# Attention heads in two 64-row halves of the matmul array, with three banks for the maxima and two for the scores

## The diff under test

Each head's rows now fit one half of the array: heads 0 to 7 sit at rows 0 to 55, heads 8 to 15 at rows 64 to 119, with 54 rows in a maxima product and 56 in a scores product. One step "heads" issues a head's two maxima products and another head's two scores products in turn, and the two heads lie in different halves. The scores run seven places behind in the order, with three PSUM banks for the maxima, two for the scores, and four stack buffers of half the size. The negated maxima are cut into two bf16 parts by VectorE before they are turned, TensorE turns them by a bf16 product, and ScalarE copies the result. The other steps have new places in the tick, and the output of a unit comes a tick later. In the parts left out, some warm-up products and clears at the start are fewer, one layer's weights are loaded in permuted pieces, and the front of the expert layers has buffers of its own, so that two clears of "across" fall away.

```diff
 PART_SLOTS = (((0, 1, 3), (1, 2, 3)), ((3, 1, 2), (0, 4, 2)), ((5, 1, 1), (2, 1, 1)))
 ROW_REL = ROWS_QK
-ROWS_MAX = 96
-ROW_M = 96
-ROWS_ALL = 98
+ROWS_MAX = ROWS_QK + 6
+ROW_M = ROWS_MAX
+ROWS_ALL = ROW_M + 2
+HALF = 64
+HH = H // 2
 PAIRS = NQUAD // 2
 SLOT = 16
 VW = 2 * SLOT
 VCOLS = SLOT + H * VW
-STACKS = 3
+STACKS = 4
 VBUFS = 4
-SBANKS = 3
+SBANKS = 2
+MBANKS = 3
...
-SCORES_LAG = 6
+SCORES_LAG = 7
...
 TICK = (
     (0, "negm", -1, 0),
     (0, "read_negm", -1, 0),
-    (1, "norm", 2, 0),
-    (2, "pv", -2, 2),
-    (3, "xnt", 2, 0),
+    (0, "norm", 2, 0),
+    (1, "pv", -2, 1),
+    (2, "ont", -3, 0),
+    (2, "read_ont", -3, 0),
+    (2, "weights", 0, 0),
     (3, "load", 1, 0),
-    (5, "read_xnt", 2, 0),
-    (7, "qk", 2, 0),
-    (7, "read_qk", 2, 0),
-    (8, "weights", 0, 0),
-    (12, "weights", 0, 1),
-    (13, "weights_in", 1, 0),
-    (7, "ot", -2, 0),
-    (7, "pv", -2, 3),
-    (9, "v", 2, 0),
-    (10, "fin", -2, 0),
-    (10, "read_fin", -2, 0),
+    (4, "pv", -2, 2),
+    (5, "out", -3, 0),
+    (5, "read_out", -3, 0),
+    (5, "weights", 0, 1),
+    (6, "xnt", 2, 0),
+    (7, "read_xnt", 2, 0),
+    (8, "pv", -2, 3),
+    (9, "ot", -2, 0),
+    (9, "qk", 2, 0),
+    (10, "read_qk", 2, 0),
     (10, "stat", 3, 0),
-    (12, "read_v", 2, 0),
-    (12, "pv", -1, 0),
-    (12, "read_ont", -2, 0),
-    (13, "ont", -2, 0),
-    (15, "out", -2, 0),
-    (15, "pv", -1, 1),
-    (15, "read_out", -2, 0),
+    (11, "fin", -2, 0),
+    (11, "read_fin", -2, 0),
+    (13, "pv", -1, 0),
+    (14, "v", 2, 0),
+    (14, "weights_in", 1, 0),
+    (15, "split", 0, 0),
+    (15, "read_v", 2, 0),
 )
...
+def head_at(k):
+    return HH * (k % 2) + QUAD * (k // HH) + 2 * (k % QUAD // 2) + k // QUAD % 2
+def group_at(k):
+    return 2 * (k % 2) + k % QUAD // 2
+def max_head_at(k):
+    return HH * (k % 2) + k // 2
+def rows_of(head, count):
+    return slice(HALF * (head // HH), HALF * (head // HH) + count)
...
-    for t in range(n + 2):
+    for t in range(n + 3):
         for h in range(H):
             m = H * (t - 1) + h - SCORES_LAG
             add("scores", m // H, m % H)
             add("max", t, h)
+            out.append(("heads", t, h))
+            if t == 0 and h < SCORES_LAG:
+                add("warm", 2, WARM_MAXIMA)
...
         mx = [sb(f"mx{i}", [P, HALVES, H], F32) for i in range(2)]
-        mparts = sb("mparts", [H, 2, S], BF16)
+        mcut = sb("mcut", [P, HALVES, 2, H], BF16)
+        mparts = sb("mparts", [2 * H, S], BF16)
+        ident16 = sb("ident16", [P, P], BF16)
...
         scoresP = [ps(f"scoresP{i}", [P, HALVES, S]) for i in range(SBANKS)]
-        maxP = [ps(f"maxP{i}", [P, HALVES, S]) for i in range(2)]
+        maxP = [ps(f"maxP{i}", [P, HALVES, S]) for i in range(MBANKS)]
...
                 for half in range(2):
-                    lo = half * H // 2
-                    sp.dma_start(stackQ[v % STACKS][0:ROWS_QK, lo:lo + H // 2, :],
-                                 scratch[v % 2, 0].rearrange("s (d h) q -> (s d) h q", h=H)[:, lo:lo + H // 2, :])\
+                    lo = half * HH
+                    at = half * HALF
+                    sp.dma_start(stackQ[v % STACKS][at:at + ROWS_QK, :, :],
+                                 scratch[v % 2, 0].rearrange("s (d h) q -> (s d) h q", h=H)[:, lo:lo + HH, :])\
                         .then_inc(s_load[half], 16)
-                    if layer(v)["mqa"]:
-                        nk = 1 - half
-                    else:
-                        nk = H // 2
-                    if nk:
-                        sp.dma_start(stackK[v % STACKS][0:ROWS_QK, lo:lo + nk, :],
-                                     scratch[v % 2, 1].rearrange("s (d h) q -> (s d) h q", h=H)[:, lo:lo + nk, :])\
-                            .then_inc(s_load[half], 16)
+                    nk = 1 if layer(v)["mqa"] else HH
+                    sp.dma_start(stackK[v % STACKS][at:at + ROWS_QK, 0:nk, :],
+                                 scratch[v % 2, 1].rearrange("s (d h) q -> (s d) h q", h=H)[:, lo:lo + nk, :])\
+                        .then_inc(s_load[half], 16)
...
                 elif kind == "read_negm":
-                    sp.wait_ge(s_mlo, v + 1)
+                    sp.wait_ge(s_mparts, v + 1)
                     for c in range(2):
-                        sp.dma_start(stackQ[v % STACKS][ROW_M + c:ROW_M + c + 1, :, :], mparts[:, c, :])\
+                        sp.dma_start(stackQ[v % STACKS][ROW_M + c:HALF + ROW_M + c + 1:HALF, :, :], mparts[H * c:H * c + H, :])\
                             .then_inc(s_mrows, 16)
...
+                elif kind == "read_negm":
+                    act.wait_ge(s_negm_mm, v + 1)
+                    if v >= 1:
+                        act.wait_ge(s_mrows, 32 * v)
+                    act.activation(mparts[:, :], miscA[0:2 * H, 0:S], ACT.Copy).then_inc(s_mparts, 1)
...
                 elif kind == "max":
                     m = H * v + k
                     dve.wait_ge(s_max_mm, m + 1)
-                    if k == 0 and v >= 2:
-                        dve.wait_ge(s_negm_mm, v - 1)
-                    dve.tensor_reduce(mx[v % 2][:, :, k:k + 1], maxP[m % 2][:, :, :], AX.X, ALU.max).then_inc(s_max, 1)
-                elif kind == "read_negm":
-                    dve.wait_ge(s_negm_mm, v + 1)
+                    at = max_head_at(k)
+                    dve.tensor_reduce(mx[v % 2][:, :, at:at + 1], maxP[m % MBANKS][:, :, :], AX.X, ALU.max).then_inc(s_max, 1)
+                elif kind == "split":
+                    dve.wait_ge(s_max, H * (v + 1))
                     if v >= 1:
-                        dve.wait_ge(s_mrows, 32 * v)
-                    dve.tensor_scalar(mparts[:, 0, :], miscA[0:H, 0:S], -1.0, None, ALU.mult).then_inc(s_mhi, 1)
+                        dve.wait_ge(s_negm_mm, v)
+                    dve.tensor_scalar(mcut[:, :, 0, :], mx[v % 2][:, :, :], -1.0, None, ALU.mult).then_inc(s_mhi, 1)
                     dve.wait_ge(s_mhi, v + 1)
-                    dve.scalar_tensor_tensor(out=mparts[:, 1, :], in0=miscA[0:H, 0:S], scalar=-1.0,
-                                             in1=mparts[:, 0, :], op0=ALU.mult, op1=ALU.subtract).then_inc(s_mlo, 1)
+                    dve.scalar_tensor_tensor(out=mcut[:, :, 1, :], in0=mx[v % 2][:, :, :], scalar=-1.0,
+                                             in1=mcut[:, :, 0, :], op0=ALU.mult, op1=ALU.subtract).then_inc(s_mlo, 1)
...
+            def max_half(m, c):
+                v, k = divmod(m, H)
+                h = max_head_at(k)
+                rows = rows_of(h, ROWS_MAX)
+                return pe.matmul(maxP[m % MBANKS][:, c, :], stackQ[v % STACKS][rows, h % HH, c * P:(c + 1) * P],
+                                 stackK[v % STACKS][rows, keys_of(v, h), :], start=True, stop=True)
+            def scores_half(m, c):
+                v, k = divmod(m, H)
+                h = head_at(k)
+                rows = rows_of(h, ROWS_ALL)
+                return pe.matmul(scoresP[m % SBANKS][:, c, :], stackK[v % STACKS][rows, keys_of(v, h), c * P:(c + 1) * P],
+                                 stackQ[v % STACKS][rows, h % HH, :], start=True, stop=True)
...
+                elif kind == "heads":
+                    ahead = H * v + k if v < n else None
+                    behind = H * (v - 1) + k - SCORES_LAG
+                    if not 0 <= behind < H * n:
+                        behind = None
+                    if ahead is not None:
+                        if k < 2:
+                            pe.wait_ge(s_load[k], loaded(v))
+                        if ahead >= MBANKS:
+                            pe.wait_ge(s_max, ahead - MBANKS + 1)
+                        max_half(ahead, 0)
+                    if behind is not None:
+                        if behind % H == 0:
+                            if ahead is not None:
+                                max_half(ahead, 1).then_inc(s_max_mm, 1)
+                            pe.wait_ge(s_mrows, 32 * (behind // H + 1))
+                        if behind >= SBANKS:
+                            pe.wait_ge(s_exp, behind - SBANKS + 1)
+                        scores_half(behind, 0)
+                    if ahead is not None and (behind is None or behind % H):
+                        max_half(ahead, 1).then_inc(s_max_mm, 1)
+                    if behind is not None:
+                        scores_half(behind, 1).then_inc(s_scores, 1)
                 elif kind == "negm":
...
-                    pe.wait_ge(s_max, H * (v + 1))
+                    pe.wait_ge(s_mlo, v + 1)
+                    pe.wait_ge(s_ident16, 1)
                     if v >= 2:
-                        pe.wait_ge(s_onT, v - 1)
+                        pe.wait_ge(s_on, v - 1)
                     else:
                         pe.wait_ge(s_xnT, min(v + 3, n))
                     for c in range(HALVES):
-                        ins = pe.transpose(miscA[0:H, c * P:(c + 1) * P], mx[v % 2][:, c, :], ident[:, :])
```

(109 more changed lines are left out.)

74 lines of the change are left out of this document (33 added, 41 removed).

## What the kernel has to compute

```
x = x + self_attn(ln(x))             # one key/value head shared by 16 heads
x = x + cross_attn(ln(x), ctx)       # 16 heads
x = x + experts_top2(ln(x))          # 8 experts
x = x + linear_attn_and_conv(ln(x))  # "across"
x = x + relative_attn(ln(x), ctx)    # bias (i - j) * w_rel[h]
x = x + experts_top1(rms(x))         # 8 experts
# each softmax attention, per sequence:
scores[h] = q[h] @ k[h].T * 8 ** -0.5 (+ bias);  attn = softmax(scores);  out = concat(attn[h] @ v[h]) @ Wo
```

## Where the time went without the edit

| | |
|---|---|
| time, median of 3 runs | 838.53 us (834.06 to 838.81) |
| profiled execution: its time, its span | 834.91 us, 833.2 us |
| busy: TensorE, VectorE, ScalarE, GpSimd | 689.6, 564.7, 406.7, 419.8 us |
| maxima of the self and cross phase | 256 x 681 ns, first at 23.7 us, last at 272.6 us |
| maxima of the relative phase | 128 x 683 ns, first at 590.3 us, last at 710.2 us |

### Its profile

The page is one execution under the profiler, slowest core; times in us unless marked ns, Lnnn a source line. Parts: engine busy times, 40 slices in busy tenths (PEclk is TensorE's granted clock), DMA queues, the critical chain, the costliest instruction groups (busy, mean ns, idle before and its releaser), DMA issues. The chain is left out here.

```text
span 833.2 us, 16250 instructions
## 1 busy us (share of the span) xinstructions
PE 689.6 (83%) x5555; PEld 489.2 (59%) x5568; DVE 564.7 (68%) x1257; ACT 406.7 (49%) x848; POOL 419.8 (50%) x522
## 2 busy tenths in 40 slices
PE   8799999999999876999960866767789999877961
PEld 6455666666665575788850436666555665466751
DVE  4576887887888637455436879994577888735653
ACT  5346767677776601555521451101147776635530
POOL 6332534553651235777744439932443551434774
PEclk9779999999999957999995896879979999967996
DMA  6432433544642020111123100001565643010114
GB/s 175 127 89 81 122 86 93 143 107 108 148 105 41 2 52 12 51 53 55 53 77 86 20 2 1 1 1 51 127 164 125 142 119 59 2 52 20 51 55 124
DMA packets 73149, 62.07 MB, mean 74 GB/s; under 512 B 10058, under 2 KB 65034, under 8 KB 72906
## 3 DMA queue, kind: packets, MB, share of 16 engines
q1 hardware_dynamic: 69102, 52.90, 25.6%
q0 software_dynamic: 3968, 8.13, 3.1%
HBM read 34.39 MB, written 26.18 MB: 73 GB/s over the span
## 5 line engine op out<-in xcount | busy, mean ns | idle before, releaser
L626 DVE TENSOR_REDUCE self_cross_mx<-self_cross_maxP 128x2 f32<-128x512 f32 x256 | 163.1, 681 | 55.7 <-PE self_cross_maxP L720 54.7
L555 ACT ACTIVATE self_cross_prob<-self_cross_scoresP 128x512 f32<-128x512 f32 x256 | 139.7, 604 | 40.8 <-PE self_cross_scoresP L742 39.7
L720 PE MATMUL self_cross_maxP<-stackK,stackQ 96*128 96x256 bf16 x512 | 103.2, 286 | 3.8 <-DVE self_cross_mx L626 2.1
L626 DVE TENSOR_REDUCE relative_mx<-relative_maxP 128x2 f32<-128x512 f32 x128 | 82.0, 683 | 34.2 <-PE relative_maxP L720 33.8
L742 PE MATMUL self_cross_scoresP<-stackQ,stackK 98*128 98x256 bf16 x512 | 98.6, 277 | 3.0 <-DMA stackQ<-self_cross_mparts 2.8
L555 ACT ACTIVATE relative_prob<-relative_scoresP 128x512 f32<-128x512 f32 x128 | 69.8, 600 | 26.6 <-PE relative_scoresP L742 26.0
L438 POOL TENSOR_TENSOR self_cross_parts<-self_cross_qk,self_cross_parts 128x512 bf16<-128x512 f32 x15 | 17.3, 1156 | 117.2 <-ACT self_cross_parts L525 56.6
L1305 POOL DMA_INDIRECT result_rows<-ffn_y,ffn_put x62 | 61.0, 984 | 22.2 <-issue 15.9
L1300 POOL DMA_INDIRECT stackQ<-token_rows,ffn_take x62 | 60.0, 968 | 23.5 <-issue 17.4
L757 PE MATMUL self_cross_outP<-self_cross_prob,Vp 128*32 128x256 f32 x1024 | 68.6, 385 | 1.2 <-ACT self_cross_prob L555 1.1
L1531 DVE TENSOR_TENSOR ffn_hlo<-ffn_hTP,ffn_hhi 128x512 fp32r<-128x512 f32 (+1 forms) x62 | 36.5, 589 | 46.6 <-ACT ffn_hhi L1388 46.6
(11 more groups left out here) (354 smaller groups left out, 1582.1 us busy)
## 6 DMA issues: line engine op xcount, KB each, us to landing
stackQ<-part_scratch SPq DMA_DIRECT2D x48, 192.0 KB, 3.3
part_scratch<-self_cross_parts SPq DMA_DIRECT2D x32, 192.0 KB, 2.6
stackK<-part_scratch SPq DMA_DIRECT2D x32, 192.0 KB, 5.0
part_scratch<-self_cross_parts SPq DMA_DIRECT2D x32, 128.0 KB, 2.3
self_cross_raw<-experts SPq DMA_DIRECT2D x8, 512.0 KB, 3.8
ffn_late<-result_rows SPq DMA_DIRECT2D x12, 256.0 KB, 4.1
part_scratch<-relative_parts SPq DMA_DIRECT2D x16, 192.0 KB, 3.1
relative_raw<-experts SPq DMA_DIRECT2D x8, 384.0 KB, 3.5
```

The lines of the kernel that those rows point to most:

```text
L555: act.activation(prob[q % 2][:, m % QUAD, :, :].rearrange("p b c -> p (b c)"), scoresP[m % SBANKS][:, :, :].rearrange("p b c -> p (b c)"), ...
L626: dve.tensor_reduce(mx[v % 2][:, :, k:k + 1], maxP[m % 2][:, :, :], AX.X, ALU.max).then_inc(s_max, 1)
L720: ins = pe.matmul(maxP[m % 2][:, c, :], stackQ[v % STACKS][0:ROWS_MAX, k, c * P:(c + 1) * P], stackK[v % STACKS][0:ROWS_MAX, head_of(v, k) ...
```

## Forecast, written ahead of the run

TensorE was taken to set the pace, busy 49 of every 50 us; its 15.6 us tick would become 13.5, saving 2.1 us in each of 24 ticks, 50 us, with the ends at zero: 788 us, range 766 to 826.

## Timing with the edit

New time over old: 1.0332, so slower.

The changed kernel takes 866.92 us (median of 4 runs, 859.48 to 873.82) against 838.67 us: ratio 1.0332, 95% interval 1.0289 to 1.0375. It is slower, and the direction of the forecast was wrong. The slowest of the four runs, 873.82 us at a lower granted clock, counts in the median but not in the ratio, and later ratios leave out such runs in the same way. The profiled execution took 859.48 us, its span is 857.4 us.

A forecast was written before the change was run, and what follows sets the result against it.

The forecast's parts named there:

- Side by side: Products of 54 and 56 rows in different 64-row halves, issued in turn, should run at once, like value products 67 ns apart.
- What that frees: In a TensorE tick, 64 small products fall from 7.0 to about 4.2 us, and the tick from 15.6 to about 12.8.
- The coupling: Three engines near 12.5 us a tick, coupled by two score and three maxima banks, not fully overlapping: 13.5 us taken.
- The drain: At the kernel's ends: starts, drain and the two removed clears together were put at zero change.
- The way to the other side: Halves not side by side, or half/whole-array turns costing more than gained; score-bank stalls 0.5 us a tick, about 850 us; slower 0.06.
- The clock: TensorE, now with gaps, may lose granted clock (0.90 to 0.95 in stretches with less work); the range holds that.

## Review

### Why the prediction was wrong

The main cause: the pairing took 1.95 us a tick off TensorE's work, but TensorE takes its steps in order, and in that order it now waited 1.95 us a tick for VectorE and ScalarE. So the tick stayed at 15.25 us where 13.5 had been forecast. Beside that, the new place of the normalisation helped to lengthen the self and cross ticks, which took 14.0 us more in all, and an output one tick later, with the next layer's turns still early, made the two ends of the phases 14.2 us longer. With three places moved (the turn of the negated maxima, the normalisation with GpSimd's weight splitting held behind it, and the turns for the next layer's front), the same paired products took 818.9 us beside 835.9 us for the kernel before, where the change as it was takes 866.9 beside 838.7 us.

- **Side by side: right.** It was forecast that two products in different 64-row halves run at the same time. The trace shows a maximum's and a score's product both starting at 169.13 us. With the pair put into one half they followed each other every 0.11 us and the kernel took 951.0 us. The Trainium skill says so too, in TensorEngine Tiling (Array Packing), Tiling Modes: different tiles can load weights and multiply in parallel. The trace agrees.
- **What that frees: too large.** The forecast took TensorE's 64 small products of a tick from 7.0 to 4.2 us, and its tick to 12.8. In whole relative ticks at full clock its work went from 15.25 to 13.3 us: 1.95 us, not 2.8. Summed from start to start in the timelines of these ticks, the small products fell from 8.1 to 5.4 us, nearly the 2.8 forecast. But the products on the whole array between them took 3.9 us instead of 3.1 (the four for v 0.65 us to the next small product, 0.44 before). So changing between half and whole array does cost, as the forecast's other outcome feared, but less than the pairing gives. That the small products took 8.1 us before, not 7.0, fits with waits that a busy TensorE already held: its weight loads waited 2.8 us in two ticks for VectorE's maxima and 1.6 us for exponentials.
- **The coupling: the failed step.** Three engines near 12.5 us a tick were given 13.5 together. TensorE takes its instructions in order, and in each of the two relative ticks read it now waited 1.0 us for VectorE to cut the last maxima and 0.95 us for an exponential to free a score bank. 13.3 + 1.95 is 15.25, the tick of before, so nothing was left of the 50 us forecast from 24 ticks. The turn of the maxima had stood at the start of the tick before the change as well; what is new is that TensorE reaches it early, and that VectorE's cut lies ahead of it. Busy times of engines were compared, and no wait was placed in the order. Moving the turn of the maxima by two places, alone, brought the tick to 14.55 and the kernel to 852.0 us.
- **Normalisation and GpSimd: not in the sum.** The normalisation moved to the start of the tick, where the root that it needs from GpSimd was not done and GpSimd's weight splitting began next. In the first phase VectorE waited 7.8 us for the root, and its normalisations were busy 17.9 us against 8.7 before. With the normalisation three places later and the splitting behind it they were busy 9.7 us, did not wait, and the kernel took 853.3 us.
- **The drain: put at zero, but 14 us.** The output came a tick later, so the statistics of the next layer's front (its first steps) did too, while its turns kept an early place among the last scores. TensorE stood 4.8 us at one of them and ScalarE idled 6.9 us. From the last maximum to the last output it took 29.8 us in the self and cross phase and 34.1 in the relative one, against 23.1 and 26.6. With these turns alone moved behind the scores it was 25.5 and 26.9 us, and the kernel took 858.3 us. (The stretches ahead of the two phases were 2.7 and 2.3 us shorter.)
- **The way to the other side: half right.** The forecast named stalls at two score banks, 0.5 us a tick and about 850 us in all, but only if the halves did not run side by side or changing between half and whole array cost more than it gives. The stalls came with the pairing working, 0.95 us a tick. Still, two score banks were the better split: with three banks for the scores and two for the maxima TensorE waited 32.0 us for maxima instead of 10.2, and the kernel took 881.2 us.
- **The clock.** The forecast allowed that gaps cost granted clock. From 200 to 250 us it was 0.95 against 1.00 before, and the mean of the profiled execution is 0.888 against 0.904. From one cut of the maxima to the next, six ticks from 150 to 258 us took 16.4 to 16.7 us at full clock, 17.9 twice at a mean of 0.90, and 21.3 at 0.84; before, those from 170 to 247 us took 15.2 to 15.5, all at full clock. How much of the whole loss the clock makes was not isolated.

With the three moves the relative tick is 14.55 us, not the 13.5 forecast; the 1.35 us that TensorE waits for exponentials in it were not attacked.

### What to carry to other kernels

For the engine that sets the pace, write the tick as its work plus the waits that its own order meets, and find for each wait what must have happened by that place; busy shares of three engines say nothing of these waits. When an engine is made faster, its queue reaches the others' results earlier, so turns that depend on the last item of a batch, and work for the next stage, may belong a few places later than they stood (here two, and six to eight). And look at the ends of a phase as well as its steady part: a step that comes a tick later in the loop comes late in the drain, too.

### What the hardware showed that was not expected

- Two normalisations of VectorE, from SBUF (the on-chip buffer) to SBUF, took 1.17 and 1.42 us instead of 0.34 while GpSimd's 128x512 splits of 1.04 and 1.27 us ran beside them. The Trainium skill has a reason for this in SBUF — State Buffer, SBUF: two separate sides: of a VectorE operation in a two-port mode and a GpSimd operation, the one that starts first holds the shared port pair for its whole instruction, and the other "fully blocks". The trace agrees in that the normalisations were slow beside the splits and ended with them; which of the two held the ports it does not show.
- More work for TensorE did not bring more clock. With the small products of a pair in the same half, one after the other, the mean granted clock was 0.815 to 0.824, although TensorE had more to do than when they were paired (0.874 to 0.888). Why is open. In the changed kernel the clock also fell after waits. The rows of single microseconds show one case: next to no work in 162 to 163 us, where TensorE waited for ScalarE, then 0.50 (1.2 of 2.4 GHz), and 16 value products took 1.68 us instead of 1.07:

```profile
162.00:163.00 1.00, 0.06 (x1) 0.00 (x0) 1.00 (x4) 1.00 (x4) 0.00 (x0) 1.00 0.00 0
...
165.00:166.00 1.00, 1.00 (x13) 0.18 (x5) 0.00 (x0) 0.00 (x0) 0.92 (x2) 0.50 1.02 291
```
